# A routed convolution on one core: weight indices as bytes, taken from PSUM ahead of the weighting

### What is the reference?

```python
def expert(w_, b_):        # patched: (B*25, 32, 10, 10), patches of 8x8 with a border of 1
    y = jax.lax.conv_general_dilated(patched, w_, (1, 1), 'SAME', dimension_numbers=('NCHW', 'OIHW', 'NCHW'))
    return jax.nn.relu(y + b_[None, :, None, None])

x = jnp.pad(x, ((0, 0), (0, 0), (0, 8), (0, 8)))      # 32x32 -> 40x40
patched = patchify(x, 8)                               # 5x5 patches an image
logits = patched.mean(axis=(2, 3)) @ Wg + bg           # 8 experts
routing = one_hot(argmax(logits)) * softmax(logits)
outs = jax.vmap(expert)(Wexp, bexp)
combined = jnp.einsum('ne,encij->ncij', routing, outs)
return unpatchify(combined)[:, :, :32, :32]
# the result is x + this(_gn(x)), with _gn normalising each channel of each image; x is (32, 32, 32, 32), float32
```

### What was edited?

VectorE writes IDX as bytes that hold a pair's number (0 to 63) instead of 32-bit offsets; the multiplication by PAIR = 192 is made where the copy's address is formed. In the turn, `selection(g + 1)`, which writes IDX and PTWO, stands ahead of `weigh(g - 1)`, the second transposition and the weighting.

```diff
-    fp32, i32 = mybir.dt.float32, mybir.dt.int32
+    fp32, u8 = mybir.dt.float32, mybir.dt.uint8
...
-        IDX = [sb(f"IDX{u}", [1, INDICES], i32) for u in range(2)]
+        IDX = [sb(f"IDX{u}", [1, INDICES], u8) for u in range(2)]
...
-                IDX[g % 2][0:1, at:at + count], [engine.engine], min_val=0, max_val=(E * E - 1) * PAIR,
+                IDX[g % 2][0:1, at:at + count], [engine.engine], min_val=0, max_val=E * E - 1,
...
-                                                 WP[:, bass.ds(index[i], PAIR)])
+                                                 WP[:, bass.ds(index[i] * PAIR, PAIR)])
...
-                nc.vector.tensor_scalar(IDX[g % 2][:], pick_bank[0:1, 8:8 + INDICES], float(E * (E + 1) * PAIR),
-                                        float((E * E - 1) * PAIR), ALU.add, ALU.min).then_inc(index_ready, 1)
+                nc.vector.tensor_scalar(IDX[g % 2][:], pick_bank[0:1, 8:8 + INDICES], float(E * (E + 1)),
+                                        float(E * E - 1), ALU.add, ALU.min).then_inc(index_ready, 1)
...
                 if g > 0:
                     turn_lot(g - 1, LOTS - 1)
-                    weigh(g - 1)
                 if g + 1 < GROUPS:
                     selection(g + 1)
                 if g > 0:
+                    weigh(g - 1)
                     add(g - 1)
...
-                    last = nc.scalar.copy(WS[:, at % RING, i, :], WP[:, bass.ds(index[i], PAIR)])
+                    last = nc.scalar.copy(WS[:, at % RING, i, :], WP[:, bass.ds(index[i] * PAIR, PAIR)])
...
-            c[b * NP + n, C_PAIR + at] = PAIR * (1 if b % 2 else E)
+            c[b * NP + n, C_PAIR + at] = 1 if b % 2 else E
```

### Where does the old version spend its time?

One profiled execution on the slowest core, in us unless ns is written; L12 is line 12 of the kernel. 1 busy time (PEld: TensorE's weight loads), 2 busy tenths in 40 slices (PEclk: granted clock), 3 DMA queues, 4 the chain that ended last, 5 costly groups with the idle time before them and its releaser, 6 DMA issues.

```text
span 170.2 us, 11522 instructions
## 1 busy us (share of the span) xinstructions
PE 99.8 (59%) x4894; PEld 93.6 (55%) x4894; DVE 121.2 (71%) x271; ACT 86.8 (51%) x253; POOL 74.5 (44%) x236
## 2 busy tenths in 40 slices
PE   0001317499869539941988169844994399649820
PEld 0001217488758439841977179734984398548710
DVE  4799996049479963999189936996399619992284
ACT  3486247921992079704990199308960780680000
POOL 0392049501970079103950198007910692696000
PEclk9999999879987956995699957995799879999995
DMA  5985599899988998799889998999869978799603
GB/s 193 396 366 236 130 289 392 343 384 323 336 297 239 421 361 294 271 359 393 285 287 317 412 333 286 299 406 361 286 233 390 361 246 291 259 308 318 242 0 123
DMA packets 35537, 51.35 MB, mean 302 GB/s; under 512 B 29280, under 2 KB 29408, under 8 KB 34592
## 3 DMA queue, kind: packets, MB, share of 16 engines
q1 hardware_dynamic: 34224, 40.93, 71.8%
q10 hardware_dynamic: 1296, 10.24, 14.6%
HBM read 16.96 MB, written 14.43 MB: 184 GB/s over the span
## 4 chain that ended last, share of the span: by engine, by line
DMA 31%; ACT 20%; ACTq 17%; DVE 12%; PE 6%; issue 6%; SPq 6%; DVEq 0%
DMA XG<-windows 18%; ACTq L121 15%; ACT WS L461 14%; DMA windows<-WIND 6%; DVE BLK L342 5%; PE conv_bank L538 5%; DMA XG<-XG 5%; SPq L150 3%; DVE BLK L346 3%; DMA XT<-x 2%; ACTq L461 1%; SPq L135 1%; ACT XN L431 1%; ACT WIND L442 1%; DVE YT L335 1%
## 5 line engine op out<-in xcount | busy, mean ns | idle before, releaser
L538 PE MATMUL conv_bank<-XG,WS 128*32 128x64 f32 x4800 | 87.8, 238 | 25.6 <-POOL WS L226 13.6
L538 PEld LDWEIGHTS conv_bank<-XG,WS 128*32 128x32 f32 x4800 | 82.6, 122 | 29.0 <-DMA XG<-XG 17.7
L226 POOL COPY WS<-WP 128x192 f32 x200 | 61.2, 359 | 74.3 <-issue 74.3
L461 ACT COPY WS<-WP 128x192 f32 x200 | 52.1, 352 | 56.5 <-issue 26.1
L521 PE MATMUL logit_bank<-GATE,CONST 128*100 128x8 f32 x40 | 6.4, 270 | 33.2 <-DVE GATE L300 33.2
L521 PEld LDWEIGHTS logit_bank<-GATE,CONST 128*100 128x100 f32 x40 | 5.5, 210 | 34.5 <-DVE GATE L300 18.5
L335 DVE STREAM_TRANSPOSE YT<-conv_bank 128x320 f32<-128x320 f32 x40 | 19.1, 496 | 7.0 <-PE conv_bank L538 7.0
L342 DVE STREAM_TRANSPOSE BLK<-YT 128x1024 f32<-128x1024 f32 x8 | 18.4, 2301 | 1.1
L442 ACT COPY WIND<-XN 128x2500 f32<-128x2500 f32 x6 | 14.3, 2387 | 0.2
L277 DVE TENSOR_SCALAR NEWT<-ROOT,VAR 128x1 f32<-128x1 f32 x8 | 2.2, 272 | 16.8 <-ACT ROOT L423 16.8
L286 DVE TENSOR_REDUCE ROWSUM<-XN 128x136 f32<-128x1360 f32 x8 | 12.2, 1527 | 0.0
(11 more groups left out here) (39 smaller groups left out, 55.2 us busy)
## 6 DMA issues: line engine op xcount, KB each, us to landing
XG<-XG SPq DMA_DIRECT2D x78, 247.5 KB, 3.5
XG<-windows SPq DMA_DIRECT2D x39, 250.0 KB, 4.2
windows<-WIND ACTq DMA_DIRECT2D x7, 1250.0 KB, 8.2
XT<-x SPq DMA_DIRECT2D x8, 512.0 KB, 5.2
out<-XT SPq DMA_DIRECT2D x7, 512.0 KB
XG<-ones SPq DMA_DIRECT2D x1, 1250.0 KB, 9.7
windows<-WIND ACTq DMA_DIRECT2D x1, 750.0 KB, 4.9
XG<-windows SPq DMA_DIRECT2D x3, 200.0 KB, 3.8
```

The lines of the kernel that those rows point to most:

```text
L226: last = nc.gpsimd.tensor_copy(WS[:, at % RING, ACT_PAIRS + i, :], WP[:, bass.ds(index[i], PAIR)])
L461: last = nc.scalar.copy(WS[:, at % RING, i, :], WP[:, bass.ds(index[i], PAIR)])
L538: last = nc.tensor.matmul(o, WS[:, lot, i * 2 + b // 2, column:column + C], taps, start=kx == 0, stop=kx == TAPS - 1)
```

### How long did it take before?

| what | value |
|---|---|
| median of 3 runs | 175.28 us |
| the profiled execution's own time | 172.0 us |
| its span in the profile | 170.2 us |
| PE busy | 99.8 us (59%) |
| DVE busy | 121.2 us (71%) |
| ACT busy | 86.8 us (51%) |
| POOL busy | 74.5 us (44%) |
| chain of waits: DMA, ACT, ACTq, DVE, PE | 31%, 20%, 17%, 12%, 6% |
| mean granted TensorE clock | 0.876 of full speed |

### What did the forecast say?

A ScalarE-VectorE loop of 18.50 us and the DMA, 0.94 to 0.95 busy, nearly coincide as bounds. Saving 0.65 us over six turns is 3.9 us, less perhaps 1.5 kept back: from 175.28 to 172.8 us, range 167.5 to 176.5.

### Did it help?

Slower: a run takes 15.6% more time than it did.

The changed kernel takes 198.55 us (median of 4 runs, 198.28 to 201.1) against 174.13 us for the kernel before in its runs up to then. The ratio is 1.156, with a 95% interval of 1.138 to 1.174: slower by about 16%. Executions of one kernel fall into a fast and a slow state, and every ratio here compares fast ones alone, so it is not the quotient of the two medians given beside it. The prediction was 172.8 us, with 176.5 as its upper end.

What follows compares the result with a forecast made beforehand.

Steps and rivals of the forecast that it cites:

- That bytes would change the load little: Load of 25 registers, 1.74 to 6.98 us: seems one slow read per register, so bytes should change it little.
- a saving from fewer bytes: Register load: if words were what it pays for, bytes could save several us a turn, until the DMA binds.
- The way to slower that it named: ScalarE's 25 copies, each 0.06 us longer by the register multiplication: 1.5 us a turn, giving 180 us; chance of slower 0.08.
- That the early place shortens ScalarE's loop by 0.65 us a turn: ScalarE's index load could start after the windows write's issue, about 90.0: 0.65 of 18.50 us, 3.9 us over six turns.
- That the DMA takes over: Middle turns: DMA idle only about 1.1 us a turn; it and loads ending with the windows write keep perhaps 1.5 us.
- the long loads beside the windows write: Register loads: long ones fall beside the windows write; the one at 144.2 had none and took about 1.8 us.

### Why was the prediction wrong?

The prediction of 172.8 us, with a range to 176.5, was wrong by 26 us: the kernel takes 198.55. **The main cause is the register load from bytes.** One load of 25 indices into ScalarE's or GpSimd's registers takes from 6.1 to 11.3 us from bytes where it took from 1.7 to 7.0 us from 32-bit words. It stands in the closed loop that sets a turn (ScalarE's copies of weights, its exponent, normalising and layout, the issue of the windows write, then the load that the next copies need), and makes the turn 21.3 to 21.7 us instead of 18.5. With the words put back alone, early place and multiplication kept, the kernel took 173.4 us, a ratio to the kernel before of 1.017 instead of 1.156.

Point by point:

- **That bytes would change the load little.** This step failed. The prediction took the load for "one slow read for each register" whatever the element. The runs show a cost of that kind for all layouts that were tried but one. Bytes, 16-bit halves, and words 8 bytes apart cost 0.23 to 0.26 us a register at the quietest (5.8 to 6.6 us for 25), and only neighbouring words get by with 0.07 us (1.74 for 25). The kernel before had the one quick layout, and the change gave it up. The Trainium skill, in Runtime: NRT & Kernel Launch, section "Instruction fetch mechanics", gives about 200 ns a register for this instruction, even in bulk, in a passage on the register loads that the runtime injects. The loads here are the kernel's own, out of SBUF; those from bytes come near that figure at their quietest (0.22 to 0.24 us), and those from neighbouring words do not (0.07 us), so there the measurement decides.
- **What could have warned.** The shortest load was 1.74 us for 25 registers, 0.07 us each. That is little for a read of its own per register, and it left open that several words come with one read. The first load of the kernel before took 1.95 us too, while the DMA was busy throughout. The prediction weighed a saving from fewer bytes, but not that the quick fetch might depend on the layout it had. A changed element type in front of a fixed-function load deserved a price of its own on the slow side.
- **The way to slower that it named.** This was the extra multiplication in registers on each of ScalarE's 25 copies, at 0.06 us. It costs nothing that can be seen: 20 copies take 5.17 us before, 5.16 us with bytes, and 5.16 us with words and the multiplication. The kernel did end slower, by another mechanism.
- **That the early place shortens ScalarE's loop by 0.65 us a turn.** This was right for two turns. With words and the early place alone, ScalarE's load starts 0.35 us behind the issue of the windows write in them instead of 1.0 us; in the next two it starts 1.1 and 1.5 us behind it, since the indices came late. What the prediction left out is that the loads got shorter as well: the six between the first and the last took 29.4 us together instead of 37.4. The windows write beside them landed faster too (median 6.0 us instead of 8.2), and which of the two brought the other is open. So where the DMA had room two turns took 16.3 and 17.1 us instead of 18.5. With bytes, the kernel with the early place took 198.6 us and the one without it 207.5 (a single run).
- **That the DMA takes over.** This was right, and stronger than priced. The prediction let the DMA keep 1.5 of 3.9 us. With the early place alone the DMA's busy share rose to 1.00 in the turn behind those two, which took 19.1 us. The last windows write was still issued 2.7 us earlier, but its rows reached TensorE 0.6 us later than before, and there one lot ran at a granted clock of 0.50 instead of 1.00 and took 1.5 us longer. The kernel took 174.8 us, a ratio of 1.020 (0.997 to 1.044) to the kernel before: nothing was left of the gain.
- **What makes some loads slower than others.** The prediction saw the long loads beside the windows write. With bytes loaded five at a time, the load right behind that write's issue took 3.9 us, 0.78 us a register, and the next ones of the turn took 1.1 to 2.2 us, 0.22 to 0.44 a register. The write's issue on ScalarE's own sequencer is not what delays the load, for GpSimd, which issues no write, shows the same: its load of five bytes took 1.16 us when it started 2.0 us ahead of the write and 3.66 us when it started 0.2 us ahead, and its load of 25 neighbouring words took 2.1 us ahead of the write where ScalarE's, behind it, took 5.2. Nor is a busy DMA as such enough, for the first load of the kernel before took 1.95 us at a DMA share of 1.03 (though at 254 GB/s, where a middle turn had 330). So the write fits, but no run took the write away, so the write as the cause is argued and not shown.

### What carries over to other kernels?

Keep indices that engines load into registers as 32-bit words side by side; packing them narrower, or with gaps, made the same load 3.3 to 3.8 times as long at its quietest (5.8 to 6.6 us against 1.74), and it is a sequencer's time that no engine's busy share shows. Load no more registers than the next piece of work needs, so that the next load runs under the copies already issued (five loads of 5 instead of one of 25 took the kernel with bytes from 198.6 to 187.4 us, a single run; with words this was not tried). Before shortening a loop on one engine, look at the DMA's share in the same turns: at 0.94 there is little to be had. From the start of the second load to that of the last, the early place alone took 104.5 us instead of 107.5, or 2.8% less, and the end of the kernel gave that back.

### What did the runs show of the hardware?

- A register load's time did not go by the bytes it fetched: 25 registers took 1.74 us at the least from neighbouring words (100 bytes), 5.80 us from bytes (25 bytes; 6.11 in the changed kernel), 6.58 us from halves (50 bytes), and 6.11 us from words 8 bytes apart. 1.74 us is seven times 0.25 us, about what one register costs from the other layouts, which would be seven reads of up to four words each; this is an estimate from these numbers, and the size of such a read was not tried.
- Loads of registers right behind the issue of a 1.25 MB write out of SBUF were the long ones: up to 0.78 us a register from bytes in this case's middle turn, where the quietest took 0.22 us. GpSimd, which issues no write, had it too (5 registers: 1.16 us ahead of the write, 3.66 us beside it). That the write is the cause is not shown.
- A register multiplication by 192 ahead of each copy's address cost nothing beside copies that follow one another in 0.26 us (5.16 us for 20).
